# Issuing the code loads of a graph kernel's message stage from ScalarE's queue instead of the sync engine's

### Which function is being tuned?

```python
def rgcn_conv(x, src, dst, etype, W, root, bias):
    n, r = (x.shape[0], W.shape[0])          # 3125 nodes, 8 edge types
    msg = x[src]
    seg = dst * r + etype
    sums = jax.ops.segment_sum(msg, seg, num_segments=n * r)
    cnt = jax.ops.segment_sum(jnp.ones((src.shape[0],), dtype=x.dtype), seg, num_segments=n * r)
    h = (sums / jnp.maximum(cnt, 1.0)[:, None]).reshape(n, r, -1)
    return jnp.einsum('nrf,rfo->no', h, W) + x @ root + bias
...
u = jax.nn.relu(rgcn_conv(x, src, dst, edge_type, W1, root1, b1))
u = jax.nn.relu(rgcn_conv(u, src, dst, edge_type, W2, root2, b2))
return rgcn_conv(u, src, dst, edge_type, W3, root3, b3)
```

### What does the change do?

The code loads leave the sync engine's program, which keeps the stores alone. ScalarE's program gets them, before its turn at each group: load of group g+7, then, for an odd group g, the copy out of PSUM. ScalarE waits for the stored codes ahead of the three convolutions. Sizes, buffers, the lead of 7 and all semaphore conditions of a load stay.

```diff
@@ block.sync
-            sp.wait_ge(S["codes_stored"], 32)
             for l in range(3):
-                def load_codes(g, b, n):
-                    wait_used(sp, S["a_picked"], g + (l * AG - 7))
-                    sp.dma_start(a_codes[b], code_groups[ds(g, 1), :].to_broadcast([P, BLK * P])
-                                 ).then_inc(code_in[b], 16)
-
                 def store_msgs(g, b, n):
                     ...
-                in_turns_led(sp, AG, load_codes, store_msgs, 8, 7)
+                in_turns(sp, AG, store_msgs, 8)
@@ block.scalar
+            act.wait_ge(S["codes_stored"], 32)
             for l in range(3):
                 ...
                 def take_odd(g, b, n):
                     if b % 2:
                         act.wait_ge(S["a_made"], g + (l * AG + 1))
-                        wait_used(act, stored[b], 16 * n + stored_before(l, b))
-                        copy(a_out[:, b, :], ps[:, 2 + b, :]).then_inc(S["a_taken_act"], 1)
-
-                in_turns(act, AG, take_odd, 4)
+                        wait_used(act, stored[b % 4], 16 * (2 * n + b // 4) + stored_before(l, b % 4))
+                        copy(a_out[:, b % 4, :], ps[:, 2 + b % 4, :]).then_inc(S["a_taken_act"], 1)
+
+                def load_codes(g, b, n):
+                    wait_used(act, S["a_picked"], g + (l * AG - 7))
+                    act.dma_start(a_codes[b], code_groups[ds(g, 1), :].to_broadcast([P, BLK * P])
+                                  ).then_inc(code_in[b], 16)
+
+                in_turns_led(act, AG, load_codes, take_odd, 8, 7)
```

### What did one profiled run look like?

How to read it: one execution, slowest core, us unless ns; L and a number is a source line. 1 busy time by engine, 2 the same in 40 slices (tenths; PEclk the granted TensorE clock), 3 DMA queues, 4 the chain that set the end, 5 groups by cost and what they waited for, 6 DMA issues and landing times.

```text
span 4726.3 us, 108690 instructions
## 1 busy us (share of the span) xinstructions
PE 3606.0 (76%) x27568; PEld 2895.2 (61%) x27569; DVE 3242.5 (69%) x8054; ACT 1679.3 (36%) x4185; POOL 2398.1 (51%) x2369
## 2 busy tenths in 40 slices
PE   3589888889976666666668778778778778777876
PEld 2556555566645455445545777775777775767775
DVE  8958777777977777777755665665665665665666
ACT  0025555545521111111123224664223665222665
POOL 2877777777137777777730003771001773000775
PEclk9559888989987887887769999999999999999999
DMA  1111111111022232332324987773888773888675
GB/s 44 37 47 51 49 50 47 51 47 42 5 70 76 77 79 76 76 79 77 78 33 120 258 254 224 203 203 112 255 255 235 203 203 103 248 250 252 192 204 173
DMA packets 791566, 607.23 MB, mean 128 GB/s; under 512 B 172939, under 2 KB 703933, under 8 KB 791510
## 3 DMA queue, kind: packets, MB, share of 16 engines
q1 hardware_dynamic: 679798, 329.11, 25.2%
q0 software_dynamic: 111712, 277.47, 20.9%
HBM read 361.22 MB, written 245.08 MB: 128 GB/s over the span
## 4 chain that ended last, share of the span: by engine, by line
PE 27%; POOL 21%; issue 19%; DVE 11%; SPq 10%; DMA 8%; DVEq 2%; ACT 1%; POOLq 0%; ACTq 0%
PE ps L822 16%; POOL slot_rows L631 12%; POOL y_sb L642 10%; PE ps L825 8%; DMA msgs<-mid 6%; DVE mid L1633 5%; SPq L571 5%; SPq L564 4%; DVEq L1633 1%; DMA y_sb<-in_x_dram,idx_st 1%; DVE mid L1553 1%; ACT mid L666 1%; DMA a_code<-codes 1%; DVE mid L1624 1%; DVE y_sb L1285 1%
## 5 line engine op out<-in xcount | busy, mean ns | idle before, releaser
L654 POOL DMA_INDIRECT mid<-msgs,block_idx x750 | 723.4, 964 | 1560.4 <-DMA msgs<-mid 1305.7
L822 PE MATMUL ps<-mid 128*128 128x128 f32 (+3 forms) x7668 | 1156.0, 295 | 192.9 <-DVE mid L1633 188.3
L666 ACT ACTIVATE mid<-ps 13x512 f16<-13x512 f16 (+3 forms) x1665 | 638.6, 399 | 1263.4 <-DMA msgs<-mid 720.3
L822 PEld LDWEIGHTS ps<-mid 128*128 128x128 f32 (+3 forms) x7668 | 832.8, 175 | 367.7 <-issue 321.5
L642 POOL DMA_INDIRECT y_sb<-in_x_dram,idx_st x808 | 795.0, 984 | 415.2 <-issue 245.0
L631 POOL DMA_INDIRECT slot_rows<-y_sb,row_st x784 | 862.1, 1100 | 266.9 <-issue 237.2
L825 PE MATMUL ps<-y_sb,mid 128*128 x6552 | 799.3, 281 | 255.7 <-DVE mid L1617 197.2
L825 PEld LDWEIGHTS ps<-y_sb,mid 128*128 128x128 f32 x6552 | 758.8, 193 | 298.1 <-issue 296.8
L1633 DVE TENSOR_SCALAR mid<-iota,slot_lo,slot_w 128x128 f32<-128x128 f32 x2250 | 653.3, 363 | 346.8 <-PE ps L822 323.8
L825 PE MATMUL ps<-y_sb 128*128 128x193 f32 x1616 | 434.1, 424 | 275.7 <-DVE mid L1553 187.7
L825 PEld LDWEIGHTS ps<-mid 100*128 100x128 f32 (+2 forms) x1884 | 350.3, 208 | 388.2 <-ACT mid L666 213.0
(11 more groups left out here) (246 smaller groups left out, 3416.1 us busy)
## 6 DMA issues: line engine op xcount, KB each, us to landing
msgs<-mid SPq DMA_DIRECT2D x819, 256.0 KB, 3.8
y_sb<-slot_rows SPq DMA_DIRECT2D x101, 268.0 KB
a_code<-codes SPq DMA_DIRECT2D x411, 64.0 KB, 3.6
iota_h<-codes SPq DMA_DIRECT2D x408, 64.0 KB, 3.7
y_sb<-in_edge_attr_dram SPq DMA_DIRECT2D x54, 256.0 KB
y_sb<-in_x_dram,idx_st POOLq DMA_INDIRECT x808, 2.5
slot_rows<-y_sb,row_st POOLq DMA_INDIRECT x784
mid<-msgs,block_idx POOLq DMA_INDIRECT x750, 3.7
```

What stands on the lines that cost most here:

```text
L654: nc.gpsimd.indirect_dma_start(out=rows[:, s % RB, :], out_offset=None, in_=msg_blocks, in_offset=bass.IndirectOffsetOnAxis(ap=block_idx[: ...
L666: return nc.scalar.activation(o, i, func, **kw)
L822: return nc.tensor.matmul(o, a, b, start=False, stop=False, skip_group_check=True)
```

### What were the times without the change?

| | |
|---|---|
| measured, median of 3 runs (lowest to highest) | 4729.96 us (4727.16 to 4730.7) |
| span of the profiled execution | 4726.3 us |
| VectorE busy | 3242.5 us (69%) |
| TensorE busy | 3606.0 us (76%) |
| ScalarE busy | 1679.3 us (36%) |
| bytes moved by DMA | 607.23 MB |
| stores of messages | 819 of 256 KB, median 3.8 us from issue to landing |
| loads of codes | 819 of 64 KB, median 3.6 and 3.7 us |

### What did the forecast say?

The prediction took a ring through four message buffers to bound the message halves, with the DMA engines limiting the gain. It summed 4730 - 45 + 12 to about 4697 us, with a range of 4640 to 4748 us.

### What happened to the run time?

The edit cost 0.64% of the run time.

The kernel became slower: 4763.24 us in the median (4754.72 to 4769.51, 4 runs) against 4730.33 us (4727.16 to 4736.61, 4 runs), a ratio of 1.0064 with a 95% interval of 1.005 to 1.0078. The profiled execution has a span of 4753.0 us, 27 us over that of before.

The account below looks back on a forecast made before the run.

Parts of the forecast that it names:

- a ring through four message buffers: Message halves: copy out of PSUM, store issue, landing, next copy bound the pace; four groups take 5.0 us.
- the load's issue stood in this ring and would leave it: Sync engine, message halves: load issue with gaps, about 0.5 us, leaves each four-group turn; about 100 us without other limit.
- 45 us of it would remain: Message halves: with DMA engines already busy at 0.89, under half of the 100 us gain was counted on, 45 us.
- The first loads: Start of each layer's message half: first load's issue and landing stand ahead of the first one-hot, three times, some 12 us.
- The named way to the other side: Message halves: 257 GB/s at 0.89 is all transfers get, earlier issue only lengthens landing; 4742 us; slower by over 0.2%: 0.24.

### Why was the prediction wrong?

**The outcome.** 4697 us had been forecast, 33 us faster; measured were 33 us slower, 4763.24 against 4730.33 us, beyond the forecast range (4640 to 4748 us).

**That a ring through four message buffers bounds the message halves: right.** A turn of the ring, four groups, is a copy out of PSUM (0.65 us), the delay until its store is issued (0.60), the landing of the store (3.82, from issue to landed), and the start of the next copy into that buffer. That is 0.65 + 0.60 + 3.82 = 5.07 us before the change, against a measured 4 x 1.28 = 5.13; the rest is the 0.06 us from a landing to the start of the next copy.

**That the load's issue stood in this ring and would leave it: right.** With the loads gone from its program, the sync engine issued a store 0.18 us after its copy ended; it had been 0.60 us on average. That is 0.42 us less per turn of the ring. The prediction had put it at about 0.5 us, read off two stores of one moment with delays of 0.75 and 0.87 us; 0.42 us would be worth 86 us in all without any other limit, and not 100.

**That 45 us of it would remain: wrong, and this is the step that failed.** The forecast kept nearly half of the gain, as though the landing would grow by less than the delay shrank. Measured, the mean landing of a store went from 3.82 to 4.31 us. A turn of the ring so became 0.42 us shorter by the delay, 0.49 us longer by the landing, and 0.04 us longer by the time from a landing to the start of the next copy. That gives 0.11 us; measured were 0.12 us per four groups, 0.03 us on each of 816, 25 us, which is the growth of the three message halves (1046.6 to 1071.5 us).

**The main cause.** Code loads that travel on ScalarE's queue beside the stores on the sync engine's lengthen the landing of those stores, by more than the delay that was saved. With no load there it was 3.82 us, with every eighth 3.94, with every second 4.20, with all 4.31. With one load in eight there, the three stores in flight beside it landed after 4.07 to 4.28 us, and the other five of the eight after 3.84 us on average in the same run. With loads and stores in nearly the same order, two loads between two stores and then none, the stores landed after 3.93 us when one queue carried all loads and after 4.20 us when every second load came from the other queue.

**What it was not.** Not ScalarE's time: 819 small copies issued by ScalarE, the code loads left on the sync engine, took 4737.3 us against 4740.27 us, and stores landed after 3.86 us; and in the changed kernel ScalarE's copy began 0.08 us after the landing that it waits for, 0.06 us before the change. Not the lost spacing: with the sync engine kept busy ahead of every store by a small copy or by eight semaphore increments, the kernel took 1 per cent more than before (4787.25 and 4785.36 against 4740.27 us) with landings of 4.30 and 4.24 us. Not fuller DMA engines: in the same 80 us of the first message half they are at 0.87 in the changed kernel where they were at 0.89, and with the small copy at 0.84, at the same long landing. And not mainly the order: loads made to alternate with stores across the two queues left the landing at 4.25 us, and with one queue and the loads in pairs ahead of two stores, much like the order that the change brought about, it was 3.93 us, 0.11 us over that of before, where the change added 0.49 us. That last kernel lost 41 us all the same, 4776.11 against 4734.9 us, with stores issued 0.08 us later and landing 0.11 us later, so the order of issue has a price of its own.

**The first loads: right in kind, too large.** 12 us had been put down for loads that can no longer be issued early; the traces show 7 us. With the first 7 loads of each layer back on the sync engine the kernel stood at 1.0047 of before where the changed one stood at 1.0064, some 8 us, though the intervals of the two ratios overlap.

**The named way to the other side: half right.** It supposed that 257 GB/s is all that these transfers get, so that an earlier issue only lengthens the landing; that left the price of the first loads, 4742 us. The landing did take the whole gain, but not at a fixed total rate: the rate itself fell, from 255 to 257 down to 247 to 252 GB/s, and the time went past 4742 us.

The Trainium skill, page "DMA: Bandwidth & Descriptors", section "Issuing engines are not separate DMA queues", says that transfers of all issuing engines run on the same 16 DMA engines and interleave, and that issuing from several saves the issuing sequencer's time only. The trace agrees that this time was saved (0.42 us per store) and that no bandwidth came with it; the measurement adds that each store then took 0.49 us longer to land.

**What stays open.** How the second queue delays the first. It is not that packets take longer once they are served: one of 512 bytes took 28 ns on average in the message halves before and after, while the busy share of the DMA engines fell from 0.89 to 0.86 over those halves. And it is not one late part of a store alone: its semaphore counts to 16, and the first count came 2.17 us after the issue before and 2.52 us after the change, the last 3.82 and 4.31 us. The Trainium skill, page "DMA: Bandwidth & Descriptors", section "Queues, rings and completion order", says that each DMA engine takes the queues in turn, packet by packet, and that the increment of a semaphore lands only after all earlier writes of that DMA engine, across its queues. No run here shows which of the two acts, if either. The traces show only that the loads on the second queue did not land sooner (3.8 and 3.7 us, before 3.6 and 3.7).

### What carries over to other kernels?

When a busy queue is relieved by moving part of its transfers to another engine's queue, put into the sum what a longer landing costs in every ring that waits for a landing; here 0.49 us of landing outweighed 0.42 us of issue. If a ring of few buffers is bound by landing, moving only a part can be better than moving all (1.0016 with half, 1.0064 with all, each against the kernel before on its chip), but a smaller part is not better still (1.0041 with an eighth, where the issue delay stayed), and here none beat one queue. And loads that ran ahead across a stage boundary lose that lead when they go to an engine that is busy there: leave the first ones where they were.

### What did the runs show of the hardware that was not expected?

- Traffic on a second queue lengthened the landing of 256 KB stores by 0.49 us (3.82 to 4.31) at a lower load of the DMA engines (0.87 after 0.89), while that of the 64 KB loads moved from 3.6 and 3.7 us to 3.7 and 3.8; with half of the loads in each queue they took 3.9 and 4.1 us. 819 transfers of 64 bytes on that queue left the stores at 3.86 us.
- The effect is local in time: one 64 KB load on the other queue went with a landing 0.2 to 0.4 us later for each of three stores in flight beside it (4.07 to 4.28 us), while the other five of eight stayed at 3.84 us on average.
- Over the message halves the busy share of the DMA engines was 0.84 to 0.89 in every kernel tried, although in every one the copies waited for landings.
